# A fixed-point sweep over 2368 instead of 2176 columns per core, with a left halo of 318 instead of 126

**Trace summary.** How to read it: one execution, slowest core, us unless ns; L and a number is a source line. 1 busy time by engine, 2 the same in 40 slices (tenths; PEclk the granted TensorE clock), 3 DMA queues, 4 the chain that set the end, 5 groups by cost and what they waited for, 6 DMA issues and landing times. The chain is left out here.

```text
span 8590.1 us, 52368 instructions; the slowest of 8 cores (8537.8 to 8590.1 us)
## 1 busy us (share of the span) xinstructions
PE 3502.7 (41%) x16726; PEld 1877.3 (22%) x16726; DVE 3673.3 (43%) x6857; ACT 1979.2 (23%) x3306; POOL 88.1 (1%) x133
## 2 busy tenths in 40 slices
PE   0223332333323330477522258888822332233257
PEld 0112221222212220133200023444301221122223
DVE  2444545454554543000356534444444545454410
ACT  2222222222222222100000005555400222222200
POOL 0000000000000000000000000000000000000010
PEclk9656665566656665788755579999955665566679
DMA  7000000100000004433111110000043000100043
GB/s 218 30 25 20 15 15 15 30 15 15 15 20 25 15 10 142 152 118 118 50 49 49 39 61 7 1 1 1 10 152 102 15 15 15 30 15 15 10 137 108
DMA packets 267150, 406.71 MB, mean 47 GB/s; under 512 B 20482, under 2 KB 167170, under 8 KB 261122
## 3 DMA queue, kind: packets, MB, share of 16 engines
q1 hardware_dynamic: 238978, 282.78, 10.7%
q0 software_dynamic: 27904, 120.59, 4.4%
HBM read 271.23 MB, written 135.26 MB: 47 GB/s over the span
## 5 line engine op out<-in xcount | busy, mean ns | idle before, releaser
L467 PE MATMUL pb<-xq,wq 128*128 128x258 bf16 x3584 | 658.7, 369 | 1042.2 <-DVE tg L494 660.3
L575 PE MATMUL pb<-yqb,wq 128*128 128x512 bf16 x3584 | 802.7, 388 | 440.4 <-DVE yy L581 179.8
L467 PE MATMUL pb<-xqb,wq 128*128 128x258 bf16 x3072 | 569.0, 372 | 971.8 <-DVE tg L494 596.3
L467 PEld LDWEIGHTS pb<-xq,wq 128*128 128x128 bf16 x3584 | 464.9, 132 | 1240.5 <-issue 1075.3
L486 DVE SCALAR_TENSOR_TENSOR tg<-pb,convws,tg 128x256 f32<-128x256 f32 x832 | 345.1, 477 | 901.0 <-ACT tg L478 886.6
L467 PEld LDWEIGHTS pb<-xqb,wq 128*128 128x128 bf16 x3072 | 400.7, 133 | 1144.6 <-issue 1000.8
L478 ACT ACTIVATE tg<-pb,convbs,convws 128x256 f32<-128x256 f32 x832 | 402.1, 563 | 744.3 <-PE pb L467 543.9
L862 PE MATMUL pb<-cfc,WhS 128*128 128x512 bf16 (+1 forms) x2400 | 566.6, 365 | 0.0
L575 PEld LDWEIGHTS pb<-yqb,wq 128*128 128x128 bf16 x3584 | 356.0, 100 | 886.6 <-issue 482.6
L531 DVE TENSOR_TENSOR yqa<-y,pbc 128x256 bf16<-128x256 f32 x832 | 280.0, 411 | 547.1 <-ACT y L526 547.1
L581 DVE SCALAR_TENSOR_TENSOR yy<-pb,rw2h,xt 128x512 f32<-128x512 f32 x112 | 83.1, 750 | 981.3 <-PE pb L575 656.8
(11 more groups left out here) (175 smaller groups left out, 4272.3 us busy)
## 6 DMA issues: line engine op xcount, KB each, us to landing
yqb<-yqbuf POOLq DMA_DIRECT2D x9, 4096.0 KB, 26.8
yqbuf<-yqa SPq DMA_DIRECT2D x34, 1024.0 KB
yqb<-yq2buf POOLq DMA_DIRECT2D x5, 4096.0 KB, 25.3
xt<-xT SPq DMA_DIRECT2D x9, 2048.0 KB
x1buf<-yy SPq DMA_DIRECT2D x9, 2048.0 KB
yq2buf<-yqa SPq DMA_DIRECT2D x18, 1024.0 KB
xta<-xT SPq DMA_DIRECT2D x17, 1032.0 KB
y<-w1T SPq DMA_DIRECT2D x8, 2048.0 KB
```

The source lines that it names most:

```text
L467: mm = T.matmul(pb[j][:, 0:tw], wq[:, kd * HD + mh * P:kd * HD + (mh + 1) * P], xq_t[:, kd * tw:(kd + 1) * tw], start=(kd == 0), stop=(kd ...
L575: mm = T.matmul(bank[:, 0:tw], wq[:, kh * D + md * P:kh * D + (md + 1) * P], yqb[:, kh * tw:(kh + 1) * tw], start=(kh == 0), stop=(kh == H ...
```

**Starting point.**

| | before |
|---|---|
| median of 3 runs (lowest to highest) | 8606.59 us (8596.08 to 8618.75) |
| profiled execution: its time; span of its slowest core | 8591.68 us; 8590.1 us |
| PE matmul busy | 3502.7 us (41%) |
| DVE busy | 3673.3 us (43%) |
| ACT busy | 1979.2 us (23%) |
| the 15 sweeps | 5163.94 us to about 6195 us of the span |

**Task.**

```python
# layer "macaron": x (4, 4096, 1024)
x = x + 0.5 * ffn(layernorm(x))          # quantised ffn with depthwise conv, hidden 4096
x = x + attn(layernorm(x))
x = x + 0.5 * ffn(layernorm(x))

# inside attn, after norm and the diagonal state space part (ssm_out, (B, S, 1024)):
def step(h, xt):                          # H = 512
    cat = concatenate([xt, h])
    ff1 = tanh(cat @ ff1_w.T + ff1_b)
    ff2 = tanh(cat @ ff2_w.T + ff2_b)
    t_i = sigmoid((cat @ ta_w.T + ta_b) * 0.1 + (cat @ tb_w.T + tb_b))
    h_new = ff1 * (1.0 - t_i) + t_i * ff2
    return h_new, h_new
h_last, cfc_seq = scan(step, h0, ssm_out)
layer_out = x + swapaxes(cfc_seq) @ out_w.T + out_b
```

**Patch.** The window that a core iterates over is extended on its left: it starts 318 positions ahead of the core's half instead of 126, so WLEN is 2368 instead of 2176. The fifth tile of UW_T grows from 128 to 320 columns, for the gate inputs and for all 15 sweeps. The output projection keeps its 2176 columns with a tile list of its own (OW_T) and reads cfc 192 columns further in (HEXT). The buffer of states has 384 instead of 128 zero columns ahead. The number of sweeps stays 15.

```diff
-WLEN = 2176
+HALO = 318
+HEXT = HALO - 126
+WLEN = 2048 + HALO + 2
+SPAD = 384
...
-UW_T = [(0, 512), (512, 512), (1024, 512), (1536, 512), (2048, 128)]
+UW_T = [(0, 512), (512, 512), (1024, 512), (1536, 512), (2048, 320)]
+OW_T = [(0, 512), (512, 512), (1024, 512), (1536, 512), (2048, 128)]
...
-                        states = sb("states", [P, YPAD + S + YPAD], BF16, mid)
+                        states = sb("states", [P, SPAD + S + YPAD], BF16, mid)
...
-                        V.tensor_tensor_scan(states[:, YPAD:YPAD + S], yy[:, 0:S],
+                        V.tensor_tensor_scan(states[:, SPAD:SPAD + S], yy[:, 0:S],
                                              Bsb[:, 0:S], 0.0, ALU.mult, ALU.add)
...
-                            woi = V.snap(wo, min_val=0, max_val=YPAD + S + YPAD - WLEN)
+                            woi = V.snap(wo, min_val=0, max_val=SPAD + S + YPAD - WLEN)
...
-                for ti, (wi0, tn) in enumerate(UW_T):
+                for ti, (wi0, tn) in enumerate(OW_T):
...
-                            base = kk * NCOL + wi0 + 1
+                            base = kk * NCOL + HEXT + wi0 + 1
...
-                umask_[:, m * 512:m * 512 + 126] = 0.0
+                umask_[:, m * 512:m * 512 + HALO] = 0.0
...
-            "woff": np.array([[s + 2]], np.uint32),
+            "woff": np.array([[s - HALO + SPAD]], np.uint32),
```

More of the change, by code:

```diff
@@ L108, in build_nc @@
         dbg2 = nc.dram_tensor("dbg2", [P, MC * WLEN], BF16, kind="ExternalOutput").ap()
-        dbg3 = nc.dram_tensor("dbg3", [P, YPAD + S + YPAD], BF16, kind="ExternalOutput").ap()
+        dbg3 = nc.dram_tensor("dbg3", [P, SPAD + S + YPAD], BF16, kind="ExternalOutput").ap()
     st = ExitStack()
```

**Forecast.** The prediction took the ScalarE-VectorE loop in serial sweeps as the bound: 63 us in 15 sweeps, some 6 us of gate inputs and about 2 us of memsets, 71 us; 8680 us, slower by 0.85%, between 8650 and 8715 us.

**After the run.** The kernel now needs 0.93% more time.

| | before | after |
|---|---|---|
| median of 10 runs (lowest to highest) | 8605.67 us (8592.49 to 8618.75) | 8677.46 us (8669.89 to 8724.52) |
| ratio of after to before | | 1.0093, 95% interval 1.0077 to 1.0109 |
| profiled execution: its time; span of its slowest core | 8591.68 us; 8590.1 us (core 7) | 8674.67 us; 8673.1 us (core 1) |
| mean sweep, start to start, over 14 intervals of all 8 cores | 69.71 us | 74.44 us |
| the same of the core shown | 69.90 us (core 7) | 74.24 us (core 1) |

The kernel became slower by 0.93%, which is 80 us; the means of the ten runs are that far apart, the medians 72 us (0.83%). Ratios leave out disturbed executions, in which the cores of one die take longer at a lower clock; one run of one experiment, of 8697.6 us, is such a run. Start to start, a sweep is 74.44 - 69.71 = 4.73 us longer; 15 sweeps make 71 us.

A forecast was written before the change was run, and what follows sets the result against it.

The forecast's parts named there:

- A loop of ScalarE and VectorE sets the pace: Inside a sweep, activations wait for the previous pair's sums; 10.8 ns per further column, 2.1 us more per pair of 320.
- The rival, TensorE's columns: In the sweeps, the price is TensorE's own added work: 15 x 60 matmuls x 192 columns, 72 us; no chance given.
- At 128 columns the slow clock hid behind the loop: Last pair of a sweep before the change: TensorE ran at 1.2 GHz, but the loop still set the pace, 2.92 us.
- The lower branch of the forecast: Last pair of each sweep: wider matmuls keep the clock up; sweep grows 3.2 us, about 56 us in all, 8663 us.
- If the last pair runs at 1.2 GHz: Last pair of each sweep: 30 matmuls take 8.0 us, TensorE binds; near 6.8 us a sweep, about 110 us, 8717 us.
- a middle of 4.2 us: Last tile of each sweep: two pairs, each 2.1 us longer, on the path to the next sweep; 63 us in 15.
- The gate inputs grow by some 6 us, memsets by 2 us: Outside the sweeps: 96 wider gate-input matmuls and evictions add some 6 us to 7.6 us busy; wider memsets about 2 us.
- The strongest way to no change: Next sweep's start: clock stays up, its first matmuls give back 1.7 of 3.2 us; 30 us remain, 8637 us.

**Why the prediction was right, and where its steps were off.**

The forecast was 8680 us and slower by 0.85%; 8677.46 us and 0.93% were measured. What happened is that each of the 15 sweeps grew by 4.7 us at its end, where the last tile's two pairs of channel groups pass one after the other through ScalarE and VectorE and nothing else fills the time. (This end of a sweep, from the first activation of the last tile to the first matmul of the next sweep, is called the tail below.) That loop alone, with the matmuls left at 128 columns, cost 3.8 us a sweep over the kernel with all widths of the sweeps at 128; the 192 added columns of matmul alone cost 0.2 us; both together 4.8 us. Of these, 1.0 us comes from TensorE running part of the last pair at 1.2 GHz: with 16 unused matmuls in TensorE's wait ahead of that pair, the pair ran at 2.4 GHz and the mean sweep went from 74.44 to 73.45 us, what the loop alone takes (73.44 us).

- A loop of ScalarE and VectorE sets the pace, at 10.8 ns for each further column: right. With only the activations and sums at 320 columns the loop-bound tail took 4.97 + 5.14 = 10.11 us. The least disturbed tail shown before took 2.89 + 3.14 = 6.03 us. That is 2.08 us for the first pair and 2.00 us for the second, 4.1 us a sweep, for the 4.2 us forecast. The rival, TensorE's columns, would give 72 us in all and so fits the total as well, but with only the matmuls at 320 columns the kernel took 1.0013 of the time before (0.9996 to 1.0030).
- At 128 columns the slow clock hid behind the loop: wrong, and the one step of the mechanism that failed. It was read from one tail, 6.81 us. In it ScalarE waited 0.73 us for a matmul inside the last pair, and it was 0.78 us longer than the shortest tail shown; tails of that core had 6.0 to 7.0 us, 6.56 us on average. The lower branch of the forecast came out too low, 3.2 us a sweep with the clock kept up, when the mean sweep grew by 3.8 us in the kernel whose TensorE was kept busy through the wait. Against the one tail of 6.81 us the growth is 3.3 us, near the forecast; the mean tail was shorter than that one, and on some cores the starts of the sweeps grew too (5.3 to 5.6 us on core 7). Since part of the tails of before had already paid for the slow clock, the loop added 3.6 us to the mean tail of core 1 (10.11 us against 6.52 us with both widths at 128) and not 4.1 us.
- If the last pair runs at 1.2 GHz, near 6.8 us a sweep, 8717 us: the size was off because only part of the pair was slow. (8717 us also lay outside the range that was given, up to 8715 us, so the forecast did not allow for its own upper case.) Of 30 matmuls some 13 ran at 266 ns start to start in the tail shown and the rest at 136 ns; the tail came to 11.47 us instead of 10.11 us, 1.36 us more. The mean over all sweeps is 1.0 us. The forecast took neither branch but a middle of 4.2 us, and the loop's 3.8 us of the mean sweep and the clock's 1.0 us happened to add up near it. So the total was in part luck: no branch of the forecast describes what the clock did.
- The gate inputs grow by some 6 us, memsets by 2 us: 7.7 us of matmul became 16.1 us and the stage 9.4 us longer on core 3, so 3 us more than forecast (192 further columns in 96 matmuls are 7.7 us even at 2.4 GHz, by arithmetic); the two memsets (cfc 14.57 to 15.85 us, states 3.69 to 3.90 us) grew by 1.5 us. Since the kernel with the sweeps put back to 128 columns measured 1.0001 of before (0.9985 to 1.0018), this part, 11 us or 0.13%, is known from the traces only.
- The strongest way to no change is a clock that stays up into the next sweep and gives back 1.7 us: it was real, and rare in the changed kernel. Where it happened, the start of a sweep up to its first activation took 3.55 us instead of 5.24 us, the 1.7 us of the forecast. In the changed kernel it happened in 7 of 112 sweeps (3 of 14 on core 7, none on core 1), before in 6 of 112, but in 59 of 112 with only the matmuls at 320 columns, where it paid for the longer tail. The waits differ: 2.16 us ahead of the last pair and 3.89 us ahead of the next sweep in the changed kernel, 2.73 and 2.44 us before, 1.52 and 2.44 us with only the matmuls wider. That both waits have to be short is argued from these and from no run that sets one of them alone; with the first filled by matmuls and the second at 4.20 us it happened in none of 112.

The sum closes: 71 us by the sweeps and 11 us outside them are 82 us, or 0.95%, within the measured 0.77% to 1.09% (the ratio's own 0.93% is 80 us).

**What to carry to other kernels.**

In a stage that ends with a wait for its own last result, a wider last tile is priced by the dependence loop at that tile, here 10.4 to 10.8 ns a column for a pair of groups, and not by the work of the engine that is busiest in the stage; that the engine's extra columns come to the same total proves nothing. Before taking a baseline from one period of a periodic stage, read several: where a granted clock changes inside it, the periods differ (68.7 to 71.2 us on one core here) by more than half of what the change cost a sweep. Read them on several cores too: in one profile two of the eight cores ran some sweeps at a granted clock of 0.81, and this alone made more than half of the difference between two kernels' mean sweeps. When a busy engine falls to its lower clock after a wait, look at the stretch behind the next wait too: with only the matmuls at 320 columns, tails that grew by 1.2 us on core 1 were paid back in full by the starts of the next sweeps, which shrank by 1.3 us.

**What the runs showed of the hardware that was not expected.**

The fall of TensorE's clock comes later than the wait that leads to it: after the wait of 2.16 us the first five matmuls of the pair still ran at 136 ns start to start, then some 13 at 266 ns, then the rest at 136 ns again. With the wait filled by 16 matmuls the granted clock of the last pair was 1.00 instead of 0.50. With a wait of 1.52 us, in the kernel with only the matmuls at 320 columns, it stayed at 1.00 in the tail read. The Trainium skill, in "TensorE: Matmul & The Clock Gate", section "Wait — 56ns, not 53.3ns?", gives a start-to-start time of N / 1.2 GHz while the array is throttled and N / 2.4 GHz plus about 2.5 ns otherwise; an estimate by it for N = 320 is 266.7 and 135.8 ns. The trace agrees with 266 and 136 ns.

The granted clock took a third value, 0.81, in three of the six profiled executions: on cores 4 and 5 in one stretch of their spans, on cores 6 and 7 in another, never on cores 0 to 3. With only the matmuls at 320 columns it came in the sweeps of cores 6 and 7, from 5900 to 6060 us, with 0.98 to 1.00 on the other six cores.

Filling the wait also removed the spread: 10.10 to 10.12 us in 14 tails of core 1, where the changed kernel had 10.1 to 11.5 us. The starts of sweeps did not gain from it: they took 5.56 us on average (4.9 to 6.3 us), 0.2 us more than in the changed kernel, with TensorE still waiting 4.20 us at the end of a sweep.

The loop's fixed part is large. The product on VectorE, by shapes, in the changed kernel, core 1 (count, then busy us and mean ns of one):

```profile
L886 DVE TENSOR_TENSOR dtb<-tfb,tzb 128x512 f32<-128x512 f32 x120 | 83.1, 693 | 368.4 <-ACT tzb L880 368.4
...
L886 DVE TENSOR_TENSOR dtb<-tfb,tzb 128x320 f32<-128x320 f32 x30 | 14.8, 492 | 56.4 <-ACT tzb L880 56.4
```

At 128 columns, before, it took 292 ns. So 192 columns more cost 200 ns at either step, 1.04 ns a column, over about 159 ns that don't depend on the width. The Trainium skill, in "VectorE: DVE Perf Modes", section "The TRN2 errata — SBUF-src ops pay a fixed extra latency per instruction", says that VectorE's instructions that read SBUF run longer than the specification by a fixed cost per instruction and not by a factor; the trace agrees in form, with the 159 ns above, and tells nothing of the specification.
